# Rows for the first tiles written by VectorE, entity rows on partitions 3 to 127, and a reordered end of the attention layer

## What was changed

Entities move from partitions 0 to 124 to partitions 3 to 127 of every tile, and the three rows from 125 to 127 to partitions 0 to 2. For the first five stretches VectorE copies the rows for the first six tiles itself (`swift_rows`), and GpSimd's DMA places the rest; TensorE waits for each in `add`. The entity table comes in two halves. VectorE writes the leaky part of four tiles per stretch (3, 11, 18, 26) instead of two, in blocks 1 to 7. Of the 33 flag instructions near the end, six come after the PSUM banks are cleared, and the transposes of the last but one block's items come at tiles 10 and 14 of the last stretch instead of 24 and 28.

```diff
@@ constants
+R = 3
+EH = JT // 2
+SWIFT = 3
+SWIFT_UNITS = 5
-BY_VECTOR = (3, 26)
+BY_VECTOR = (3, 11, 18, 26)
+def swift(u):
+    return SWIFT if u < SWIFT_UNITS else 0
@@ slot_runs(u)
-            q0, n = first_pair(u), pairs_of(u)
+            q0, n = first_pair(u) + swift(u), pairs_of(u) - swift(u)
@@ SyncE
-            sp.dma_start(ent[:], ent_t.rearrange("p (t f) -> p t f", f=F)).then_inc(ld_ent, 16)
+            for k in range(2):
+                sp.dma_start(ent[:, k * EH:(k + 1) * EH, :], ent_t.rearrange("p (k n) -> k p n", k=2)[k]
+                             .rearrange("p (t f) -> p t f", f=F)).then_inc(ld_ent[k], 16)
@@ GpSimd, place_rows(u)
-                    pool.dma_start(off[J:P, at:at + n * IB].rearrange("k (t i) -> k t i", i=IB),
+                    pool.dma_start(off[0:R, at:at + n * IB].rearrange("k (t i) -> k t i", i=IB),
@@ VectorE, preparation
-            link(V.memset(negrow[:, J:P], 0.0), prep, 1)
-            link(V.tensor_scalar(negrow[0:J, 0:J], ident[0:J, 0:J], -BIG, None, ALU.mult), prep, 1)
+            link(V.tensor_scalar(negrow[:, :], ident[:, :], -BIG, None, ALU.mult), prep, 1)
+            link(V.memset(negrow[0:R, :], 1.0), prep, 1)
+            link(V.memset(negrow[0:R, 0:R], 0.0), prep, 1)
+            V.memset(ones[0:R, :], 0.0).then_inc(prep, 1)
-            link(V.tensor_tensor(tmp, ent[0:J], wa[0:J, 1, :].unsqueeze(1).to_broadcast([J, JT, F]), ALU.mult), prep)
-            link(V.tensor_reduce(t_lo[0:J], tmp, AX.X, ALU.add), prep)
+            for k in range(2):
+                dve.wait_ge(ld_ent[k], 16)
+                part = slice(k * EH, (k + 1) * EH)
+                link(V.tensor_tensor(tmp[:, part], ent[0:P, part], wa[0:P, 1, :].unsqueeze(1)
+                                     .to_broadcast([P, EH, F]), ALU.mult), prep)
+                link(V.tensor_reduce(t_lo[0:P, part], tmp[:, part], AX.X, ALU.add), prep)
+            V.memset(t_hi[0:R], -3.0e38).then_inc(t_in, 1)
@@ VectorE, new
+            def swift_rows(u):
+                dve.wait_ge(rowst_in, u + 1)
+                for t in range(PAIR * swift(u)):
+                    at = slot(first_pair(u) + t // PAIR) + t % PAIR * IB
+                    V.tensor_copy(off[0:R, at:at + IB], rowst[:, :]).then_inc(swift_in, 1)
@@ VectorE, loop over the pairs k of stretch u
                     if k == 0 and ahead(u - 1):
                         stats(u - 1)
+                    if k == (1 if ahead(u - 1) else 0) and u and swift(u - 1):
+                        swift_rows(u - 1)
-                        if k == 7:
+                        if k == 8:
                             split_yz(b - 2)
@@ VectorE, after the last stretch
             V.memset(x16_all[:, JT - 1, :], 0.0).then_inc(x2_clear, 1)
+            V.memset(x16_all[0:R, 0:JT - 1, :], 0.0).then_inc(x2_clear, 1)
-            for r in range(BP):
+            def flags_again(r):
...
+            for r in range(SOON * GROUP):
+                flags_again(r)
                 if r == 8:
                     add_elu(last - 1)
                 if r == 12:
                     take_x1(last - 1)
-                if r == 14:
+                if r == 18:
                     evac(U - 2)
-                if r == 20:
+                if r == 22:
                     copy_x1T(last - 1)
                 if r == 25:
                     split_yz(last - 1)
...
             dve.wait_ge(acc_in, U)
             V.memset(agg_ps[1], 0.0).then_inc(agg_free, 1)
+            for r in range(SOON * GROUP, BP):
+                flags_again(r)
             add_elu(last)
@@ ScalarE, take_rows(u)
                     act.wait_ge(rows_ld, rows_due(u - 1))
+                    act.wait_ge(swift_in, PAIR * sum(swift(v) for v in range(u)))
@@ TensorE, add(g)
+                u = [v for v in range(U) if first_pair(v) <= q][-1]
+                t = g - first_pair(u) * PAIR
+                if t < PAIR * swift(u):
+                    pe.wait_ge(swift_in, PAIR * sum(swift(v) for v in range(u)) + t + 1)
+                if t == PAIR * swift(u):
+                    pe.wait_ge(rows_ld, rows_due(u))
@@ TensorE, loop over the tiles t of stretch u
-                        if t == 24:
+                        if t == (26 if u + 1 < U else 10):
                             if u + 1 < U:
                                 pe.wait_ge(rowst_in, u + 2)
                             else:
                                 pe.wait_ge(evac_step, 2 * (U - 1))
                             turn_x1(UNITS[u][0] - 1)
-                        if t == 28:
+                        if t == (30 if u + 1 < U else 14):
                             weigh_x1(UNITS[u][0] - 1)
-                    if t + 1 == n and u + 1 < U:
-                        pe.wait_ge(rows_ld, rows_due(u + 1))
```

More of the change, by code:

```diff
@@ L166, in gnn_program @@
         a_bc = accT[0:F, 0:2 * P].rearrange("p (k m) -> p k m", k=2)
-        tmp = off[0:J, 11 * PW:11 * PW + 2 * JT * F].bitcast(F32).rearrange("p (t f) -> p t f", f=F)
+        tmp = off[0:P, 11 * PW:11 * PW + 2 * JT * F].bitcast(F32).rearrange("p (t f) -> p t f", f=F)
         edge2 = [off[:, v * (GROUP * PW // 2):(v + 1) * (GROUP * PW // 2)].bitcast(FP8)
                  for v in range(GROUPS + LATE)]
-        x16_all = adjb[:, :, :].rearrange("p a b -> p (a b)")[0:J, 0:JT * XW].bitcast(F16)\
+        x16_all = adjb[:, :, :].rearrange("p a b -> p (a b)")[0:P, 0:JT * XW].bitcast(F16)\
             .rearrange("p (t w) -> p t w", t=JT)
@@ L187, in gnn_program @@
         agg_ps = [ps[:, 3 * n:3 * n + 3, 0:3 * XU] for n in range(2)]
-        ld_ent = sem("ld_ent")
+        ld_ent = [sem(f"ld_ent{k}") for k in range(2)]
         xs_ld = [sem(f"xs_ld{k}") for k in range(2)]
@@ L222, in gnn_program @@
         rows_ld = sem("rows_ld")
+        swift_in = sem("swift_in")
         shift_in = sem("shift_in")
@@ L356, in _ @@
             store_x1(BLOCKS - 2)
-            sp.wait_ge(x2_clear, 1)
+            sp.wait_ge(x2_clear, 2)
             for b in range(BLOCKS):
@@ L371, in _ @@
                 for p0, p1 in ((0, SPLIT), (SPLIT, J)):
-                    sp.dma_start(x16_all[p0:p1, t0:t1, :],
+                    sp.dma_start(x16_all[R + p0:R + p1, t0:t1, :],
                                  x16_d[t0 * J:t1 * J].rearrange("(t p) w -> p t w", p=J)[p0:p1]).then_inc(x2_ld[b], 16)
-            sp.dma_start(x16_all[0:JLAST, JT - 1, :], x16_d[(JT - 1) * J:N]).then_inc(x2_ld[BLOCKS - 1], 16)
+            sp.dma_start(x16_all[R:R + JLAST, JT - 1, :], x16_d[(JT - 1) * J:N]).then_inc(x2_ld[BLOCKS - 1], 16)
             with sp.Fori(2, BLOCKS) as b:
@@ L393, in power @@
                 pool.tensor_tensor(mom[:, 7, :], mom[:, 6, :], half[:, :], ALU.pow).then_inc(var_out, 1)
-            pool.wait_ge(ld_ent, 16)
+            pool.wait_ge(ld_ent[1], 16)
             load_adj(0)
@@ L473, in _ @@
             clear_best(0)
-            dve.wait_ge(prep, 11)
-            at[0] = 11
+            dve.wait_ge(prep, 13)
+            at[0] = 13
             dve.wait_ge(wa_ps, 1)
@@ L490, in _ @@
             item_logits(0)
-            dve.wait_ge(ld_ent, 16)
-            link(V.tensor_tensor(tmp, ent[0:J], wa[0:J, 1, :].unsqueeze(1).to_broadcast([J, JT, F]), ALU.mult), prep)
-            link(V.tensor_reduce(t_lo[0:J], tmp, AX.X, ALU.add), prep)
-            V.tensor_reduce(small[0:J, 0:1], t_lo[0:J], AX.X, ALU.max).then_inc(range_in, 1)
-            link(V.tensor_reduce(small[0:J, 8:9], t_lo[0:J], AX.X, ALU.min), prep)
-            V.tensor_scalar(small[0:J, 1:2], small[0:J, 8:9], -1.0, None, ALU.mult).then_inc(range_in, 1)
+            for k in range(2):
[4 more added lines that the diff above has]
+                link(V.tensor_reduce(t_lo[0:P, part], tmp[:, part], AX.X, ALU.add), prep)
+            V.tensor_reduce(small[0:P, 0:1], t_lo[0:P], AX.X, ALU.max).then_inc(range_in, 1)
+            link(V.tensor_reduce(small[0:P, 8:9], t_lo[0:P], AX.X, ALU.min), prep)
+            V.tensor_scalar(small[0:P, 1:2], small[0:P, 8:9], -1.0, None, ALU.mult).then_inc(range_in, 1)
             dve.wait_ge(range_out, 1)
@@ L501, in _ @@
             link(V.reciprocal(small[:, 6:7], small[:, 5:6]), prep)
[L502 to L505, removed]
+            link(V.tensor_scalar(code[0:P], t_lo[0:P], -1.0, small[0:P, 2:3], ALU.mult, ALU.add), prep)
+            link(V.tensor_scalar(code[0:P], code[0:P], small[0:P, 6:7], CODE0, ALU.mult, ALU.add), prep)
+            link(V.tensor_copy(codei[0:P], code[0:P]), prep)
+            link(V.tensor_copy(code[0:P], codei[0:P].bitcast(BF16)), prep)
             link(V.tensor_scalar(small[:, 7:8], small[:, 5:6], -1.0, None, ALU.mult), prep)
@@ L508, in _ @@
                                         ALU.mult, ALU.add), prep)
-            link(V.tensor_scalar(t_hi[0:J], t_lo[0:J], REST, None, ALU.mult), prep)
-            V.tensor_scalar(t_lo[0:J], t_lo[0:J], SLOPE, None, ALU.mult).then_inc(t_in, 1)
+            link(V.tensor_scalar(t_hi[0:P], t_lo[0:P], REST, None, ALU.mult), prep)
```

(52 more changed lines are left out.)

## The program it belongs to

```python
x = layernorm(x + gat(x, adj, E, W, a))        # layer 0
x = layernorm(x + mean_neighbours(x, adj, weight, bias))   # layer 1

def gat(x, adj, E, W, a):                      # 8192 items, 8192 entities, 64 features
    s = (x @ W @ a1)[:, None] + (E @ W @ a2)[None, :]
    e = where(s > 0, s, 0.2 * s)
    e = where(adj > 0, e, -9e15)
    return elu(softmax(e, axis=1) @ E + x)

def mean_neighbours(x, adj, weight, bias):
    a = (adj == 1)
    return concat([a @ x / a.sum(1), x]) @ weight + bias
```

## The kernel as it stood

| what | value |
|---|---|
| time, median of 3 runs | 1544.17 us (1542.51 to 1547.78) |
| profiled execution, its own time | 1548.35 us |
| its span | 1546.5 us, mean granted TensorE clock 0.963 |
| busy, 500 to 700 us: ScalarE, TensorE, VectorE | 191.53, 180.20, 153.29 us of 200 |
| share of the DMA engines, 500 to 700 us | 1.03 |
| chain of waits: rows placed in `off` by DMA | 3% of the span |
| 230 to 1180 us: TensorE's adds (weight loads, and the multiplies themselves) idle until a leaky part by VectorE | 18.2 us in 9 waits, and 15.9 us in 8 |
| start of ScalarE's last copy of `rowst` | 1171.8 us |
| one copy of `rowst` by ScalarE, 3x1024 bf16 | 984 to 1002 ns, 18 times |
| `best` of VectorE in the chain near the second stretch's middle | 96.07 us |
| entity load in the chain, then product and sum over it on VectorE | 8.35, 4.57 and 4.56 us |

### Its profile

How to read it: one execution, slowest core, us unless ns; L and a number is a source line. 1 busy time by engine, 2 the same in 40 slices (tenths; PEclk the granted TensorE clock), 3 DMA queues, 4 the chain that set the end, 5 groups by cost and what they waited for, 6 DMA issues and landing times.

```text
span 1546.5 us, 42204 instructions
## 1 busy us (share of the span) xinstructions
PE 1342.8 (87%) x18313; PEld 722.0 (47%) x18576; DVE 1025.1 (66%) x1662; ACT 1146.9 (74%) x1112; POOL 361.7 (23%) x593
## 2 busy tenths in 40 slices
PE   6589769888989898988989898998898979998996
PEld 3233323334333333433334333333433339998996
DVE  7856887866886788678777867787682653332222
ACT  0688879989999999999999999999999960000000
POOL 1211432232232224232323322232211210000000
PEclk9799999999999999999999999999999999999998
DMA  7968999999999999999999999999986999997970
GB/s 195 184 127 154 210 184 212 163 208 162 213 157 224 178 210 165 219 179 191 192 192 193 168 220 175 213 158 222 180 174 104 201 198 280 312 318 253 305 251 22
DMA packets 135331, 304.14 MB, mean 197 GB/s; under 512 B 31953, under 2 KB 32017, under 8 KB 135017
## 3 DMA queue, kind: packets, MB, share of 16 engines
q0 software_dynamic: 79824, 219.58, 76.8%
q1 hardware_dynamic: 53017, 77.62, 15.7%
q10 hardware_dynamic: 2304, 4.20, 0.7%
HBM read 386.88 MB, written 66.91 MB: 293 GB/s over the span
## 4 chain that ended last, share of the span: by engine, by line
issue 31%; ACT 28%; PE 27%; DVE 6%; DMA 5%; POOL 1%; SPq 0%; POOLq 0%; ACTq 0%; DVEq 0%
ACT prob L802 19%; PE ps L989 18%; ACT ps L793 7%; PE ps L977 6%; DMA off<-rowst 3%; DVE best L536 2%; PE ps L1043 2%; DMA adjb<-adj_t 1%; DVE off L521 1%; ACT rowst L818 1%; DMA edge<-adj_t 1%; PE ps L964 1%; DVE ps L543 1%; DMA ent<-ent_t 1%; DVE top L578 0%
## 5 line engine op out<-in xcount | busy, mean ns | idle before, releaser
L802 ACT ACTIVATE prob<-ps,t_lo 125x1024 f32<-125x1024 f32 x528 | 580.6, 1100 | 58.3 <-PE ps L977 57.8
L989 PE MATMUL ps<-prob,ent 125*32 125x256 f32 x8448 | 577.1, 391 | 15.4 <-ACT denT L811 15.4
L793 ACT ACTIVATE ps<-s_bc,t_hi 125x1024 f32<-125x1024 f32 x503 | 562.1, 1118 | 15.9
L989 PEld LDWEIGHTS ps<-prob,ent 125*32 125x32 f32 x8448 | 223.1, 110 | 341.6 <-issue 195.3
L977 PE MATMUL ps<-off,negrow 128*128 128x512 bf16 x793 | 265.4, 390 | 125.9 <-ACT ps L793 38.7
L521 DVE TENSOR_SCALAR off<-adjb,code 125x1024 bf16<-125x1024 bf16 x528 | 234.6, 486 | 172.1 <-DMA adjb<-adj_t 108.7
L989 PE MATMUL ps<-prob,ones 125*32 125x256 f32 x4224 | 330.6, 385 | 0.0
L536 DVE TENSOR_TENSOR best<-best,off 125x2048 bf16<-125x2048 bf16 x264 | 321.7, 1219 | 1.1
L418 POOL DMA_DIRECT2D edges<-edge x214 | 122.3, 571 | 600.6 <-DVE edge L531 600.4
L1043 PE MATMUL ps<-adjb,off 125*128 125x129 f16 x4224 | 246.9, 222 | 16.8 <-DVE ps L737 8.6
L1043 PEld LDWEIGHTS ps<-adjb,off 125*128 125x128 fp8e4 x4224 | 246.2, 99 | 17.4 <-DVE ps L737 8.8
(11 more groups left out here) (122 smaller groups left out, 471.6 us busy)
## 6 DMA issues: line engine op xcount, KB each, us to landing
adjb<-adj_t POOLq DMA_DIRECT2D x264, 512.0 KB, 16.0
edges<-edge POOLq DMA_DIRECT2D x231, 256.0 KB, 14.2
off<-edges SPq DMA_DIRECT2D x77, 768.0 KB, 5.2
edge<-adj_t POOLq DMA_DIRECT2D x33, 512.0 KB, 10.7
s_bc<-s_row SPq DMA_DIRECT2D x8, 512.0 KB, 8.0
ent<-ent_t SPq DMA_DIRECT2D x1, 2112.0 KB, 8.3
x_d<-x SPq DMA_DIRECT2D x8, 260.0 KB, 19.5
xs<-x_t SPq DMA_DIRECT2D x8, 256.0 KB, 12.2
```

Source lines behind the costliest of these rows:

```text
L793: A.activation(score[g % 2][0:J], s_bc[0:J, b % 2, :], ACT.Relu, bias=t_hi[0:J, jt:jt + 1]).then_inc(relu_in, 1)
L802: A.activation(prob[0:J, g % PROBS, :], score[g % 2][0:J], ACT.Exp, bias=t_lo[0:J, jt:jt + 1]).then_inc(prob_in, 1)
L989: ins = M(ps[r * COL:(r + 1) * COL, 4 + k // 2, k % 2 * QUART:(k % 2 + 1) * QUART], side, pr[:, r * QUART:(r + 1) * QUART], start=fresh an ...
```

## A guess before measuring

Layer 0 was taken as bound by ScalarE (191.53 of 200 us busy), in the first 230 us also by five gates; 27 + 3.5 + 13 - 10 = 33 us less gave 1511 us, range 1494 to 1531 us.

## Timing with the edit

Change in run time: +4.2%.

The changed kernel took 1608.17 us (median of 4 runs, 1606.16 to 1612.96) against 1544.13 us before: ratio 1.0416, 95% interval 1.0384 to 1.0447. It is slower by 64 us, where 1511 us had been predicted. The profiled executions have spans of 1611.0 and 1546.5 us, so the traces hold 64.5 us of difference to explain.

The account below looks back on a forecast made before the run.

Parts of the forecast that it names:

- Four leaky parts by VectorE: Layer 0, blocks 1 to 7: about 25 more parts leave ScalarE at 1.118 us each, half counted, 13 us gained.
- The later `split_yz`: Item-row work in the blocks: moving it one pair later was taken as neutral and left out of the sum.
- The early waits for rows placed by DMA: First 230 us: VectorE's copies remove some 37 of 39.7 us in five gates; 27 us gained after giving back 10.
- the halved entity load: Start of the kernel: loading in halves overlaps the load with the 4.57 and 4.56 us that follow, 3.5 us gained.
- the estimate of half a microsecond: Early stretches: time of VectorE's first row copy, estimated from ScalarE's 984 ns for the same copy.
- a give-back of 10 us: First 230 us: deducted from 37 us for VectorE's sweep at 96 us, about 2.5 us of copies per gate, and loads.
- TensorE's wait at tile 10 of the last stretch: Last stretch of layer 0: TensorE waits for the eighteenth flag and what follows, until near 1235 us, a 22 us stall.
- The end: After layer 0: flags no longer hold the clearing, which before started only at 1274.5 us; net about 10 us lost with the stall.
- the delayed end of layer 0: Last stretch: the 22 us stall, with a little for the second transpose, moves layer 0's end from about 1259 to 1283 us.
- a slower end: Whole kernel: about 1552 us if VectorE stalls TensorE by the gates' cost, plus the tile 10 stall; chance of slower 0.06.
- late leaky parts: Slower case: VectorE, late with four leaky parts, helps stall TensorE by as much as the gates cost.
- an early loss: Slower case, early stretches: VectorE, blocked on the rows, helps stall TensorE by as much as the gates cost.

## Afterwards

### Why the prediction was wrong

**The main cause.** The kernel is 64 us slower because VectorE works in one fixed order, and the change put work that TensorE waits for behind slow things in that order. Taking back two of the four leaky parts gave 31 us. Taking back the delay of `split_yz`, by which the item rows are finished one pair of tiles later, gave 15 us more, and taking back the transposes of item rows 19 us more. With all three the kernel took 1542.74 us against 1543.33 before.

**Four leaky parts by VectorE: forecast 13 us gained, measured 31 us lost (21 lost when done alone in the kernel before).** This is the first step that failed. I priced a part by ScalarE's 1.118 us and took half off, because the 25 parts of before already made the adds wait 18.2 us; I scaled the mean and did not look at where the new ones stand. In the closing stretches (the second of each block) the full gain arrived: with four parts alone they took 71.4 us instead of 73.7. In the opening ones the part of tile 18 comes one pair behind `evac` and `weigh`, which take finished sums out of PSUM and make item rows of them, 8.4 us of VectorE's order in the block looked at. TensorE waited 6.9 to 8.3 us there in each of six blocks, 46 us in sum. With that part at tile 14 instead, the kernel took 1588 us instead of 1608. VectorE was busy about 153 of 200 us before and 152 after (500 to 700 us): the share said that it had room, the order said when.

The Trainium skill ("Perfetto Trace Analysis", Optimizing Scalar/DVE Operations) says that some operations can be done by either ScalarE or VectorE, and that where VectorE is saturated it may make sense to move some to ScalarE. In this trace VectorE was not saturated, 153 of 200 us, and the two added parts per stretch cost 31 us all the same.

**The later `split_yz`: forecast no cost, measured 15 us.** I took its move from behind the eighth pair to behind the ninth (k == 8) for neutral and left it out of the sum; this is the second step that failed, a cost put at nothing. The rows it finishes are stored, which ends some 22 us later, and `weigh` five pairs on must not overwrite them earlier. Before, VectorE's wait for this store was 0.6 to 1.6 us per block; one pair later it was 2.9 to 3.7 us. With two leaky parts again, TensorE's transpose of `best` came late by it, 14.3 us in six waits. When the split was put back too, the wait was 0.03 us and the opening stretches fell from 78.8 to 76.0 us. An existing wait of about 1 us was the sign that there was no slack, and it stood in the trace.

**The early waits for rows placed by DMA: forecast 27 us gained, and 3.5 from the halved entity load; measured 22.3 in all up to block 1, of which about 9.5 went back.** Right in kind, more than twice too large in size: about 13 us instead of 30.5. All five waits went; a copy of the rows by VectorE took 0.41 us, near the estimate of half a microsecond. I had put a give-back of 10 us on VectorE's early sweeps, and it was larger: shortly before block 1 TensorE now waited 5.96 us for `best`, and at tile 3 of block 1 9.05 us for a leaky part. With the two leaky parts, the split and the transposes taken back these waits were 6.30 and 9.39 us, and the first stretch of block 1 was still 9.5 us longer than before. The entity halves gave nothing: both products and sums ended 2 us earlier (18.1 instead of 20.1 us), but VectorE then waited 4.24 us instead of 2.00 for GpSimd's reduction, which began at 22.52 us (22.30 before), and the first sweep's `best` began at 27.61 us (27.38 before).

**TensorE's wait at tile 10 of the last stretch, for VectorE's flag instructions: right.** 22 us were forecast, TensorE stood 21.02 us, and the last stretch grew by 22.3; with the transposes back at tiles 24 and 28 it took 68.5 us again, as before.

**The end: forecast about 14 us back, measured nothing.** The flags no longer hold the clearing of the PSUM banks, as forecast: it came 0.3 us behind the last exponential instead of 12.4. But the end behind the last exponential took 285.7 us instead of 284.2. The six late flags stand ahead of `add_elu`, the next step of the last block's item rows, in VectorE's order, and wait themselves for a load. The chain of the kernel after, 1325 to 1420 us, and TensorE's wait for the finished block (for its weight load):

```profile
1336.19 1.13 DVE off L751
...
1337.61 7.50 DMA edge<-adj_t
1345.20 1.23 DVE off L751
```

```profile
PEld ps L988 <- DVE ya L690: 10.2, 1, 10.2
```

That TensorE's 10.2 us are what used up the 12 is read from this chain; no run moved the late flags alone.

**The sum.** The forecast was off by 97 us. The leaky parts account for 44 of these (31 lost for 13 gained) and the split for 15. About another 44 are the early and the end terms together: 30.5 and 14 us were to be gained, and with the three costly moves taken back the kernel gained 0.6, less than its interval. The transposes cost 19 us where 24 were forecast for the delayed end of layer 0. I had named a slower end, at 1552 us with a chance of 0.06, through late leaky parts, an early loss and the stall at tile 10. The late leaky parts and the stall came, the early loss did not, and most of the cost stood in the middle blocks.

### What to carry to other kernels

Before moving work to an engine with idle time, find the place it gets in that engine's program order, and add up what stands between it and the last moment at which it could start: a late hand-over costs the other engines more than the moved instruction saves. A wait that is small but present in every block (1 us for a store here) is a sign that the slack is used up, so that one step later costs in full. When a gate is opened early in a pipeline, look for the next one behind it, here the loads.

### What the runs showed of the hardware

A stall of TensorE cost more than its length here. The windows of the kernel after around tile 18 (stretch, its length, then busy us and instructions of each engine, granted clock, DMA share, GB/s):

```profile
566.00:571.50 5.50, 0.00 (x0) 0.13 (x2) 5.43 (x10) 0.00 (x0) 1.08 (x2) 0.83 0.80 155
571.50:575.50 4.00, 3.92 (x27) 1.13 (x26) 3.69 (x6) 2.23 (x2) 1.08 (x2) 0.50 1.04 180
...
580.00:590.00 10.00, 9.68 (x139) 4.45 (x138) 9.45 (x22) 9.75 (x10) 1.59 (x3) 1.00 0.44 72
```

TensorE did nothing for 5.5 us (a part of its 6.91 us of waiting), and in the next 4 us its granted clock was 0.50, the lower of its two levels (1.2 GHz), while ScalarE, which needs its adds, was busy for 2.23 of 4.00 us; later the clock was 1.00 again. An add took 0.63 us right after the wait and 0.38 us at the full clock. After the 21 us of idleness in the last stretch it was 0.50 too, for 5 us. The Trainium skill ("TensorE: Matmul & The Clock Gate", What's actually happening) says that a gate passes all or half of the clock's pulses by how busy TensorE has lately been; the trace agrees, 1.00 and 0.50.
